# Adjacency-biased attention on one core: scores three units ahead instead of two, and stacked rows ahead of stores in the DMA queue's slots

**Profile.** One profiled execution on the slowest core, in us unless ns is written; L12 is line 12 of the kernel. 1 busy time (PEld: TensorE's weight loads), 2 busy tenths in 40 slices (PEclk: granted clock), 3 DMA queues, 4 the chain that ended last, 5 costly groups with the idle time before them and its releaser, 6 DMA issues.

```text
span 2729.7 us, 60139 instructions
## 1 busy us (share of the span) xinstructions
PE 2690.9 (99%) x23168; PEld 2160.8 (79%) x23168; DVE 2189.3 (80%) x4149; ACT 1995.9 (73%) x3577; POOL 733.9 (27%) x1062
## 2 busy tenths in 40 slices
PE   7999999999999999999999999999999999999999
PEld 6787787878877888788788878887887888878776
DVE  5778878877888787888788877887878888787886
ACT  5677877777777777777777777777777777777775
POOL 3413324132232223323133222322223232241100
PEclk9999999999999999999999999999999999999999
DMA  6966467595676856768657785577766677665662
GB/s 208 281 172 199 133 192 209 166 263 163 175 215 172 256 163 174 220 178 246 172 165 199 211 241 163 168 196 226 211 172 183 194 222 205 174 181 162 198 182 79
DMA packets 269978, 524.55 MB, mean 192 GB/s; under 512 B 21376, under 2 KB 109440, under 8 KB 267648
## 3 DMA queue, kind: packets, MB, share of 16 engines
q1 hardware_dynamic: 269696, 520.70, 67.1%
HBM read 399.51 MB, written 121.11 MB: 191 GB/s over the span
## 4 chain that ended last, share of the span: by engine, by line
PE 95%; ACT 1%; DVE 1%; DMA 1%; issue 1%; SPq 0%; POOL 0%; DVEq 0%
PE ps L728 32%; PE ps L743 17%; PE ps L718 17%; PE ps L781 13%; PE ps L792 7%; PE ps L820 6%; PE ps L753 2%; PE ps L808 1%; PE ps L799 1%; ACT prob L884 1%; DMA q_stack<-q_split 1%; DVE prob L969 0%; PE ps L844 0%; DVE probT L979 0%; PE ps L804 0%
## 5 line engine op out<-in xcount | busy, mean ns | idle before, releaser
L969 DVE CUSTOM_DVE_ANT_0 prob<-ps,adj_sb 128x1024 f32<-128x1024 f32 x1024 | 1252.2, 1223 | 278.7 <-PE ps L718 266.7
L884 ACT ACTIVATE prob<-prob,neg_max 128x1024 f32<-128x1024 f32 x1024 | 1181.7, 1154 | 132.7 <-DVE neg_max L969 131.6
L728 PEld LDWEIGHTS ps<-ident,prob 128*128 128x128 f32 x8192 | 943.4, 140 | 175.7 <-issue 41.7
L728 PE MATMUL ps<-ident,prob 128*128 128x128 f32 x8192 | 1071.0, 273 | 10.7 <-ACT probT L893 5.1
L979 DVE COPY probT<-ps 128x512 f32<-128x512 f32 x1024 | 703.6, 687 | 199.1 <-PE ps L743 131.3
L893 ACT COPY probT<-ps 128x512 f32<-128x512 f32 x1024 | 598.7, 585 | 234.8 <-PE ps L728 136.0
L718 PE MATMUL ps<-k_stack,q_stack 128*128 128x512 f32 x2048 | 661.4, 404 | 5.6 <-DMA q_stack<-q_split 5.5
L743 PE MATMUL ps<-probT,v_sb 128*32 128x256 f32 x8192 | 468.6, 381 | 0.0
L781 PE MATMUL ps<-hT_hi,w_proj 128*128 128x512 f32 x1024 | 440.3, 434 | 0.0
L743 PEld LDWEIGHTS ps<-probT,v_sb 128*32 128x32 f32 x8192 | 253.1, 110 | 200.3 <-issue 46.5
L718 PEld LDWEIGHTS ps<-k_stack,q_stack 128*128 128x128 f32 x2048 | 355.7, 189 | 63.8 <-issue 5.7
(11 more groups left out here) (89 smaller groups left out, 1754.6 us busy)
## 6 DMA issues: line engine op xcount, KB each, us to landing
adj_sb<-in_adj SPq DMA_DIRECT2D x256, 512.0 KB, 4.5
q_stack<-q_split SPq DMA_DIRECT2D x252, 256.0 KB, 6.2
k_stack<-k_split SPq DMA_DIRECT2D x124, 512.0 KB, 8.0
k_split<-kf SPq DMA_DIRECT2D x63, 512.0 KB, 4.9
q_split<-qf SPq DMA_DIRECT2D x63, 512.0 KB, 5.5
w_proj<-w_split SPq DMA_DIRECT2D x62, 512.0 KB, 4.1
o_split<-o_hl SPq DMA_DIRECT2D x120, 256.0 KB, 6.2
x_ln<-in_x SPq DMA_DIRECT2D x116, 256.0 KB, 6.2
```

Source lines behind the costliest of these rows:

```text
L728: mm = pe.transpose(ps[:, 4 + half, c * P:(c + 1) * P], prob[:, u % DEEP, (4 * half + c) * P:(4 * half + c + 1) * P], ident[:])
L884: act.activation(prob[:, u % DEEP, :], prob[:, u % DEEP, :], ACT.Exp, bias=neg_max[:, n % 2, u % PAIR:u % PAIR + 1], scale=-1.0, accum_out ...
L969: dve.tensor_tensor_reduce(prob[:, u % DEEP, :], ps[:, 2 * (u % 2):2 * (u % 2) + 2, :].rearrange("p h m -> p (h m)"), adj_sb[:, tile % 2, ...
```

**Old kernel.**

| what | value |
|---|---|
| time, median of 3 runs (lowest to highest) | 2732.63 us (2732.42 to 2733.01) |
| profiled execution, its own time | 2731.86 us |
| span of its profile | 2729.7 us |
| TensorE (PE) busy | 2690.9 us, 99% of the span |
| DVE busy | 2189.3 us, 80% |
| ScalarE (ACT) busy | 1995.9 us, 73% |
| GpSimd (POOL) busy | 733.9 us, 27% |
| chain that ended last, PE's share | 95% |
| PE idle before the last graph's output tiles (L820), on DVE | 1.6 us, two waits of 0.8 us |
| DMA, mean rate over the span | 192 GB/s |
| granted TensorE clock, mean | 0.998 of full speed |

**Reference program.**

```python
h = relu(layernorm(x))                       # x: (8, 1024, 512)
q, k, v = h @ Wq.T, h @ Wk.T, h @ Wv.T       # split into 16 heads of 32
a = einsum('bhnd,bhmd->bhnm', q, k) * D ** -0.5 + (adj + adj)[:, None]
row_nonzero = any(a != 0, axis=-1)           # rows of zeros give zero probabilities
p = softmax(a, axis=-1)
o = einsum('bhnm,bhmd->bhnd', p, v)          # heads joined again
y = x + o @ Wo.T
```

**Modification.** LEAD goes from 2 to 3, so the scores and DVE's pass over them run three units ahead of the transposes. ScalarE makes the exponentials two units ahead instead of one (one more before the loop). In each of SP's slots the loads of stacked rows now stand before the stores of split queries and keys; the first k row of a graph's first group moves from slot 14 to 15, behind its store. Adjacency tiles are loaded one slot earlier. In the last graph the fifth output tile takes slots 124 and 125 instead of 126 and 127, and the sixth takes 126 and 127 instead of 130, ahead of the last burst (unit 128); the last two keep their place behind it.

```diff
--- before.py
+++ after.py
@@ -63,7 +63,7 @@
 BEFORE = KQZ + V[:2]
 LN = tuple(("ln", t) for t in range(NT))
 OUT = tuple(("out", t) for t in range(NT))
-LEAD = 2
+LEAD = 3
 TAIL = 7
 
 
@@ -94,8 +94,8 @@
             pieces += pieces_of((b + 1) * VH, V, run(at + 116, 4) + run(at + 122, 3, 3, 2))
             pieces += pieces_of((b + 1) * G + 1, KQZ, run(at + 130, 4, 4, 4, 4, 1, 1))
         else:
-            pieces += pieces_of(b, OUT, run(at + 110, 3, 3) + run(at + 118, 3, 3) + run(at + 126, 2) + run(at + 130, 1) +
-                                run(at + 133, 1, 1))
+            pieces += pieces_of(b, OUT, run(at + 110, 3, 3) + run(at + 118, 3, 3) + run(at + 124, 2, 2) +
+                                run(at + 131, 1, 1))
         if b:
             pieces += pieces_of(b - 1, OUT, [range(at + 69 + 4 * t, at + 72 + 4 * t) for t in range(NT)])
     pieces.sort()
@@ -105,7 +105,7 @@
 
 PIECES = schedule()
 NUMBER = {piece[1:]: n for n, piece in enumerate(PIECES)}
-K_ROWS_AT = ((18, 18, 22, 22), (6, 10, 14, 18), (6, 10, 14, 18), (14, 18, 18, 22))
+K_ROWS_AT = ((18, 18, 22, 22), (6, 10, 14, 18), (6, 10, 14, 18), (15, 18, 18, 22))
 Q_ROWS_AT = ((22, 22, 26, 26), (18, 18, 22, 22), (18, 18, 22, 22), (22, 22, 26, 26))
 Q_SECOND_AT = (UPG - 2, UPG - 2, UPG + 1, UPG + 1)
 SPLIT = ("k", "q", "ln")
@@ -506,7 +506,7 @@
             for u in range(UNITS + TAIL + 1):
                 g, s = divmod(u, UPG)
                 b, ub = divmod(u, U)
-                if u % HPG == LEAD and u // HPG + 2 < TILES:
+                if u % HPG == 1 and u // HPG + 2 < TILES:
                     load_adj(u // HPG + 2)
                 if u == 2:
                     store_split(KQZ.index(("q", 1)), "q", 0, 1)
@@ -527,9 +527,6 @@
                     sp.wait_ge(s_wst_v[1], 16)
                     for r in range(ROWS4):
                         stack_q(0, 1, r)
-                for n, kind, x_of, i in finished_at(u - 3):
-                    if kind in QK_WEIGHTS:
-                        store_split(n, kind, x_of, i)
                 for r in range(ROWS4):
                     if g + 1 < B * G and s == K_ROWS_AT[g % G][r]:
                         stack_k(g + 1, r)
@@ -538,6 +535,9 @@
                     over, rest = divmod(u - Q_SECOND_AT[r], UPG)
                     if rest == 0 and 0 <= over < B * G - 1:
                         stack_q(over + 1, 1, r)
+                for n, kind, x_of, i in finished_at(u - 3):
+                    if kind in QK_WEIGHTS:
+                        store_split(n, kind, x_of, i)
                 for n, kind, x_of, i in finished_at(u - 1):
                     if kind == "out" and x_of + 1 == B:
                         store_y(n, x_of, i)
@@ -941,15 +941,16 @@
                 else:
                     first_hi(TURNED.index((what, i)), what, i)
             probs(0)
+            probs(1)
             evacuate(len(BEFORE) - 1, BEFORE[-1][0], 0, BEFORE[-1][1])
             for u in range(UNITS + TAIL):
                 for n, kind, g, i in finished_at(u - 1):
                     evacuate(n, kind, g, i)
                 if not beside_product(u - 1):
-                    for w in units_of([u + 1]):
+                    for w in units_of([u + 2]):
                         probs(w)
                 if beside_product(u):
-                    for w in units_of([u + 2]):
+                    for w in units_of([u + 3]):
                         probs(w)
                 for w in units_of([u]):
                     copy_turned(w)
```

**Predicted.** The prediction took TensorE to bound the kernel nearly everywhere. From 2732.6 us it subtracted 5 us at the second group's start and 1.5 us at the end, giving 2726.1 us; it predicted 2726 us, 8 in 10 between 2720 and 2732 us.

**After the run.** The kernel needs nearly the same time, 0.17% less.

The changed kernel takes 2727.6 us (median of 13 runs, 2724.51 to 2732.87) beside 2733.01 us of the kernel before (13 runs, 2730.76 to 2734.7). The ratio is 0.9983, with a 95% interval of 0.9976 to 0.9990: 4.6 us less, between 2.7 and 6.6 (the two medians lie 5.4 us apart). The profiled execution of the changed kernel has a span of 2727.9 us, 1.8 us shorter than the one before. With a time of 2730.09 us it is the second slowest of the 13, so its trace shows less of the gain than the median does.

The account below looks back on a forecast made before the run.

Parts of the forecast that it names:

- the larger chance on more than 0.2%: Whole kernel: faster by over 0.2% given 0.55, within 0.2% 0.40, slower 0.05.
- the q rows behind the store of k are the stall, and 5 of its 6.6 us are saved: Second group's start: q rows issued ahead of the store go out 8 to 10 us sooner, saving 5 of 6.6 us.
- a deeper lead gives nothing in a steady unit: Steady units: TensorE is busy 339.58 of 340 us between 800 and 1140 us, so nothing expected from the lead.
- the scores might wait for their rows at every group, since they ask one unit earlier: Both halves of 32 groups: 0.2 us DMA waits add 12.8 us; with nothing won, about 2745 us; slower given 0.05.
- the end gives 1.5 us, by one tile moved ahead of the last burst: Kernel's end: tile fills slots without scores, one 0.8 us evacuation wait goes; with earlier last exponential, 1.5 us saved.

**Why the forecast time came out, and which of its steps did not.**

The change takes 4.6 us (2.7 to 6.6) off 2733 us; about 2726 us, some 6.5 us less, had been forecast, with the larger chance on more than 0.2%; the measured 0.17% (0.10 to 0.24) lies just under that. **The main cause is one place:** at the start of the first graph's second group, two loads of stacked q rows had stood in SP's queue behind a store of k that waited 7.6 us for earlier k rows to land. Moving only those two loads of each graph one slot forward in the kernel before, ahead of that store, gave a ratio of 0.9975 (0.9966 to 0.9985), 6.8 us, as much as the whole change as far as the intervals tell. In the kernel before TensorE waited for such rows 5.29 us in the first graph, 0.19 us in the third and nowhere else.

- **Forecast: the q rows behind the store of k are the stall, and 5 of its 6.6 us are saved.** Right in place; that the size fits is partly luck. Between units 24 and 34 (32 units make a group) the changed kernel is 5.3 us quicker. But the 6.6 us are the time from issue to landing: TensorE stood for 5.29 us of it, and its wait fell to 1.62 us, so 3.7 us of waiting were saved. The rows left 9 us sooner but landed only 2.3 us sooner, most likely because the DMA engines were full of k rows and other loads (a share of 1.02 to 1.07 in each 3 us from 117 to 132 us). The store leaves as soon as the last k row has landed, at 128.60 us before and 128.44 us after; from there to TensorE's start it is 8.0 us before and 5.8 us after, and 3.5 us where the two loads alone were moved. A second part, which the forecast did not have, came from the clock: in the kernel before it stood at 0.50 (1.2 GHz) between 135 and 138 us, right after TensorE's long wait, and eight transposes took 1.91 us; in the changed kernel it stayed at 1.00 and they took 1.04 us. By the two traces this is worth about 1.9 us: from the scores that had waited to unit 34 the kernel before needs 14.55 us, the changed one 14.66 us with one unit of 2.03 us more still to do. The mean clocks point the same way: the eight executions of the changed kernel at 0.999 took 2724.51 to 2728.28 us, the five at 0.998 or 0.997 took 2729.0 us or more, and none of 46 executions of the kernel before reached 0.999, though such a mean does not tell where the clock fell. The Trainium skill ("TensorE: Matmul & The Clock Gate", Part 1: The HAM clock gate) says that an idle array drops to half its clock and that there is no level between; both levels show here, 0.50 and 1.00.
- **Why a store holds up loads that don't need it.** SP issues in one order and its wait for the k rows stood ahead of the q rows: 118.06 us was its last issue before, 128.60 us its next. The Trainium skill ("DMA: Bandwidth & Descriptors", Anatomy of one DMA — SWDGE (gpsimd) path) says that a wait on a semaphore happens in the issuing sequencer and not in the DMA engines; the trace agrees, since between 126 and 129 us the DMA engines were busy for only 0.36 of the time while SP stood there.
- **Forecast: a deeper lead gives nothing in a steady unit.** Right. TensorE is busy 339.70 of 340 us where it was busy 339.58, and the kernel gains 1 us in the more than 2500 us between units 34 and 1016, as it does with the new order and the old lead. The lead alone gave a ratio of 0.9994 (0.9985 to 1.0003), not told from no change.
- **Forecast: the scores might wait for their rows at every group, since they ask one unit earlier.** This was the danger named, at 12.8 us. It is real but small, and the new order covers it: with the lead alone and the old order TensorE waited 1.28 and 1.80 us at the second groups of the third and the fifth graph, where it had been 0.19 us and nothing; in the whole change there is none between 150 and 2640 us.
- **Forecast: the end gives 1.5 us, by one tile moved ahead of the last burst.** Wrong in sign: the end costs 1.4 us. The tile takes 1.1 us ahead of the burst, more than the slots there had to spare. And it had filled the time in which ScalarE, DVE and GpSimd make the last heads ready. Without it TensorE stands idle for 2.35 us behind the burst, the clock falls (0.61 between 2718 and 2721 us, where it had been 1.00), and the next tile's matmuls take 0.63 us instead of 0.39 us. One of the two waits of 0.8 us for DVE to empty PSUM did go, as forecast. With the old tiles put back into the changed kernel the stretches from unit 992 to the end are 1.4 us shorter, and all six traces with the old tiles agree on them within 0.2 us, but only one trace has the new ones; the medians, 2726.66 and 2727.6 us, point the same way without settling it.
- **Not in the forecast: the prologue.** The third unit's scores stand ahead of the last early piece, and wait 0.86 us for DVE to empty the first PSUM pair. From the first scores to the first transposes the kernel takes 5.87 us instead of 4.29 us. The same 5.85 us showed with the lead alone.

So the forecast time was close with one term right in size, one of the wrong sign (1.5 us gained against 1.4 us lost) and one cost missing (1.6 us at the start). Not all of the losses show at the end: part of the late start is taken up in the wait for the rows. How much is not settled: TensorE held back by extra matmuls, 6.15 us late at unit 0, was still 4.6 us late at unit 34, and that kernel was 4.1 us (1.6 to 6.6) slower. Open as well is whether the lead helps once the order is right: the order alone gave 0.9987 (0.9978 to 0.9995), order and lead without the moved tile 0.9979 (0.9971 to 0.9988), and the intervals overlap. Without the order the lead gave 0.9994, so by these ratios most of what the two win together is the order's.

**What to carry to other kernels.**

In a queue that one engine issues in order, look for an instruction whose wait is long and whose followers don't need it: here moving two loads of 256 KB in each graph ahead of one such store was worth as much as the whole change. A transfer that leaves 9 us sooner does not land 9 us sooner when the DMA engines are full, so size the gain by the landing. Before moving work out of a tail, ask which wait it was filling, and add to the price of an idle stretch the slow matmuls behind it.

**What was not expected of the hardware.**

TensorE's clock went to 0.50 after waits that the traces put at 5.29, 4.1, 2.35 and 2.1 us, and stayed at 1.00 after waits of 2.77, 1.79 and 1.62 us: the length of the wait alone did not decide it. In stretches of half a us the fall lies within the wait of 5.29 us; behind the other three it came 0.6 to 0.8 us after the matmuls had resumed, so the first of them still ran at full clock (two matmuls of scores in 0.70 us behind the wait of 2.1 us, then eight transposes in 1.65 us). In the kernel before the drop cost about 1.9 us behind a wait of 5.29 us.
